# Layer-norm row statistics taken at the end of the layer ahead instead of at the start of the norm

### What is the reference?

```python
def _layernorm(x, axis=-1, eps=1e-05):
    m = jnp.mean(x, axis=axis, keepdims=True)
    v = jnp.var(x, axis=axis, keepdims=True)
    return (x - m) / jnp.sqrt(v + eps)
...
    x = _layernorm(x + _L0_attn_ref(...), axis=-1)   # gated delta rule, 32 value heads
    x = _layernorm(x + _L0_xattn_ref(...), axis=-1)  # SmoothQuant experts
    x = _layernorm(x + _L0_ffn_ref(...), axis=-1)    # mixture of 16 experts and a shared one
    x = _layernorm(x + _L1_attn_ref(...), axis=-1)   # linear attention
    x = _layernorm(x + _L1_xattn_ref(...), axis=-1)  # cross attention, 16 heads
    x = _layernorm(x + _L1_ffn_ref(...), axis=-1)    # SwiGLU on dequantised weights
```

### What was edited?

The statistics have one buffer for the whole program, and `take_stats` fills it for the tiles it is given. The delta and the expert layer take the statistics of all eight tiles behind their last additions, the linear layer those of tiles 0 to 6, the cross layer those of tiles 0 to 5. `layer_norm` takes only those left. The norms behind quant and swiglu are as before.

```diff
+        self.stats = self.sb("ln_stats", [P, NT, 6])
+    def take_stats(self, dve, *tiles):
+        for t in tiles:
+            last_ins = dve.bn_stats(self.stats[:, t, :], self.x_res[:, t, :])
+        return last_ins
...
-def layer_norm(k, block, own, load=None, then=None):
+def layer_norm(k, block, own, load=None, then=None, left=range(NT)):
...
-    stats = k.sb(f"ln_stats{n}", [P, NT, 6], ctx=own)
...
+        if left:
+            steps.done(dve, k.take_stats(dve, *left))
         for t in range(NT):
-            last_ins = dve.bn_stats(stats[:, t, :], k.x_res[:, t, :])
-        steps.done(dve, last_ins)
-        for t in range(NT):
-            last_ins = dve.bn_aggr(mv[:, t, :], stats[:, t, :])
+            last_ins = dve.bn_aggr(mv[:, t, :], k.stats[:, t, :])
...
 (delta)
-            def add_out(t):
+            def add_out(t, last):
                 for b in range(B):
                     dve.wait_ge(y_done, t * B + b + 1)
                     xr = k.x_res[:, 2 * b:2 * b + 2, :].rearrange("p t d -> p (t d)")
                     dve.tensor_tensor(xr, xr, bank(b), ALU.add).then_inc(x_added, 1)
+                    if last:
+                        dve.wait_ge(x_added, (t + 1) * B + b + 1)
+                        done = k.take_stats(dve, 2 * b, 2 * b + 1)
+                if last:
+                    done.then_inc(stats_taken, 1)
+                    dve.wait_ge(stats_taken, 1)
...
 (quant)
-        layer_norm(k, block, own, load_first, then=weight_maxima)
+        layer_norm(k, block, own, load_first, then=weight_maxima, left=())
...
 (expert, add(half))
                     dve.tensor_tensor(at, at, ps[:, bank, :], ALU.add).then_inc(added, 1)
+                for bank in (2 * half, 2 * half + 1):
+                    dve.wait_ge(added, bank + 1)
+                    done = k.take_stats(dve, 2 * bank, 2 * bank + 1)
+                k.steps.done(dve, done)
...
 (linear)
-        layer_norm(k, block, own, load_first)
+        layer_norm(k, block, own, load_first, left=())
...
             def add(t):
+                if t:
+                    dve.wait_ge(added, t)
+                    k.take_stats(dve, t - 1)
                 dve.wait_ge(y_ready, t + 1)
...
 (cross)
-        layer_norm(k, block, own, load_first)
+        layer_norm(k, block, own, load_first, left=(NT - 1,))
...
             def rest():
                 copy_out(G - 1, B - 1)
+                k.take_stats(dve, *range(2 * (B - 2)))
                 add_out(G - 1, B - 2)
+                dve.wait_ge(y_added, G * B - 1)
+                k.steps.done(dve, k.take_stats(dve, 2 * (B - 2), 2 * (B - 2) + 1))
                 add_out(G - 1, B - 1)
...
 (swiglu)
-        layer_norm(k, block, own, load_first)
+        layer_norm(k, block, own, load_first, left=(NT - 2, NT - 1))
```

More of the change, by code:

```diff
@@ L280, in delta_layer @@
             sem(n) for n in ("decay_sum", "decay_ready", "kk0_ready", "cross_ready", "bi0_ready", "kk1_ready", "bm_ready"))
+        stats_taken = sem("stats_taken")
         blk_stored, inv_stored, ut_loaded = sem("blk_stored"), sem("inv_stored"), sem("ut_loaded")
@@ L1210, in turn @@
                     invert_blocks(n)
-                add_out(t)
+                add_out(t, last=not more)
             for zero in (*Xs, *UTs, U_second, parts):
```

### Where does the old version spend its time?

One profiled execution on the slowest core, in us unless ns is written; L12 is line 12 of the kernel. 1 busy time (PEld: TensorE's weight loads), 2 busy tenths in 40 slices (PEclk: granted clock), 3 DMA queues, 4 the chain that ended last, 5 costly groups with the idle time before them and its releaser, 6 DMA issues. The chain is left out here.

```text
span 1891.5 us, 29233 instructions
## 1 busy us (share of the span) xinstructions
PE 1738.3 (92%) x9804; PEld 1215.0 (64%) x9804; DVE 1246.6 (66%) x3267; ACT 1008.1 (53%) x2326; POOL 129.7 (7%) x121
## 2 busy tenths in 40 slices
PE   6799999999999999999999756999999899999897
PEld 3577667667776776776677644555554567767654
DVE  5788888888888888888888666222224554544535
ACT  5677777677777777777777344111112344444411
POOL 1001001100101110011101000000000000000000
PEclk8999999999999999999999787999999999999999
DMA  2101110110111011111101101133231100000010
GB/s 92 34 13 30 40 28 19 35 40 16 29 37 41 10 32 41 17 29 36 40 14 18 21 34 40 50 97 88 86 97 42 42 28 15 14 28 0 20 42 31
DMA packets 136436, 69.25 MB, mean 37 GB/s; under 512 B 110064, under 2 KB 118768, under 8 KB 136048
## 3 DMA queue, kind: packets, MB, share of 16 engines
q1 hardware_dynamic: 136304, 67.51, 13.9%
HBM read 60.06 MB, written 7.41 MB: 36 GB/s over the span
## 5 line engine op out<-in xcount | busy, mean ns | idle before, releaser
L448 PE MATMUL ps<-xT,w_in 128*128 128x512 f32 x512 | 232.7, 603 | 12.4 <-DMA w_in<-in_w_in 7.3
L1592 PE MATMUL ps<-xT,m_w 128*128 128x512 f32 x400 | 182.6, 600 | 1.1 <-ACT xT L157 1.1
L448 PEld LDWEIGHTS ps<-xT,w_in 128*128 128x128 f32 x512 | 95.5, 193 | 117.9 <-issue 110.5
L999 DVE SCALAR_TENSOR_TENSOR conv<-raw,conv_cur,conv 128x1020 f32<-128x1020 f32 (+2 forms) x96 | 122.4, 1276 | 43.5 <-ACT conv L757 41.2
L1629 ACT ACTIVATE m_sg<-ps 128x512 f32<-128x512 f32 x50 | 29.9, 597 | 222.2 <-PE ps L1592 222.2
L1672 DVE TENSOR_TENSOR m_mid<-ps,m_weight 128x512 f32<-128x512 f32 x44 | 30.4, 692 | 165.4 <-PE ps L1592 165.4
L1592 PEld LDWEIGHTS ps<-xT,m_w 128*128 128x128 f32 x400 | 76.9, 193 | 77.2 <-issue 74.8
L476 PE MATMUL ps<-w_z,xT 128*128 128x256 f32 x512 | 123.6, 379 | 0.0
L999 DVE SCALAR_TENSOR_TENSOR vT<-raw,conv_cur,vT 128x1020 f32<-128x1020 f32 (+2 forms) x96 | 122.1, 1272 | 1.7
L636 PE MATMUL ps<-w_out,E 128*128 128x256 f32 x512 | 116.4, 381 | 0.0
L1037 DVE SCALAR_TENSOR_TENSOR Bm<-ps,c_neg,E 128x128 f32<-128x128 f32 x256 | 77.6, 345 | 51.7 <-PE ps L523 45.1
(11 more groups left out here) (296 smaller groups left out, 3739.2 us busy)
## 6 DMA issues: line engine op xcount, KB each, us to landing
m_w<-in_m_w SPq DMA_DIRECT2D x25, 384.0 KB, 3.4
w_in<-in_w_in SPq DMA_DIRECT2D x16, 512.0 KB, 4.0
m_weight<-m_comb_rows SPq DMA_DIRECT2D x20, 256.0 KB, 4.5
x_w<-in_x_w SPq DMA_DIRECT2D x8, 640.0 KB, 3.8
w_z<-in_w_in SPq DMA_DIRECT2D x16, 256.0 KB, 3.1
w_out<-in_w_out SPq DMA_DIRECT2D x16, 256.0 KB, 3.0
d_blocks_out<-blk_uu SPq DMA_DIRECT2D x16, 256.0 KB, 2.0
f_raw<-in_f_w SPq DMA_DIRECT2D x8, 384.0 KB, 3.0
```

Of the source, the lines that this page charges most:

```text
L448: done = pe.matmul(ps[:, 2 * (ct % 2) + h, :], w_in[:, c, ct * P:(ct + 1) * P], k.xT[:, c, h * 512:(h + 1) * 512], start=c == 0, stop=c == ...
L999: ins = dve.scalar_tensor_tensor(to, src, conv_cur[:, w:w + 1], to, ALU.mult, ALU.add)
L1592: done = pe.matmul(ps[:, 4 + 2 * half + m, :], w_gu[q][:, m, c, :], k.xT[:, c, half * HALF:(half + 1) * HALF], start=c == 0, stop=c == KT - 1)
```

### What were the times without the change?

| | before |
|---|---|
| median of 3 runs | 1885.48 us (1884.57 to 1889.94) |
| profiled execution, its own time | 1893.28 us |
| span of the profile | 1891.5 us |
| busy PE / DVE / ACT | 1738.3 (92%) / 1246.6 (66%) / 1008.1 (53%) us |
| granted TensorE clock, mean | 0.973 |
| `bn_stats` (L121) | 48, first at 1111.7, last at 1883.8 us, median 409 ns |

### What happened to the run time?

New time over old: 1.0021, so close to no change.

The changed kernel takes 1889.8 us (median of 20 runs, 1888.2 to 1891.4), the kernel before 1885.5 us (20 runs, 1882.8 to 1890.8). The ratio is 1.0021, 95% interval [1.0014, 1.0028], which is 4.0 us slower (2.6 to 5.3). The forecast was 1886.4 us, 1 us slower than before.

A forecast was written before the change was run, and what follows sets the result against it. The norm's chain (statistics, aggregation, root, normalisation, transposes) was taken to bound the layer borders. Terms of 0.8 us faster, 1.5 slower, even and 0.3 slower made about 1 us slower than 1885.5: 1886.4 us, range 1882.5 to 1890.0.

The forecast's parts named there:

- The keep-busy products cap the gain: At block starts: TensorE's four keep-busy products (3.67 us) stay, so transposes start at most 0.83 us earlier; quant may gain 1.9.
- Delta to quant: Delta layer's end: idle time hides six of eight statistics, the last two cost 0.8 us; net 0.8 us faster.
- Expert to linear: Expert layer's end: statistics meet 0.55 us of idle time, block starts 2.3 us later, 0.83 given back; 1.5 us slower.
- what the norm gives back: At the start of the linear layer's block: 0.83 us given back against the later start.
- a falling clock: At the borders: TensorE idles longer, its clock stays low for tens of microseconds, 1892 us; over 0.3% slower had chance 0.07.
- Linear to cross: Linear layer's loop: 0.34 us more per tile against 0.17 idle loses 0.8 us over four tiles, 0.83 given back; even.
- Cross to swiglu: Cross layer's end: six statistics against about 1 us idle lose 1.1 us, 0.83 given back; 0.3 us slower.

### Why the change made the kernel slower, and the prediction too small

**The main cause.** Two costs of 2 to 3 us each, only one of which was forecast. First, the new buffer: 192 bytes per partition ahead of the delta layer's buffers. With that buffer alone and every statistic left in the norm the kernel took 1887.8 us against 1885.6 (ratio 1.0018 [1.0009, 1.0027]); with a buffer of 256 bytes 1885.2 against 1885.4 (1.0004 [0.9994, 1.0014]); and the change with its statistics laid over unused columns of the constants, so that no layer's buffer moved, took 1887.7 us against 1889.8 with the buffer. Second, the expert layer's eight statistics, taken where VectorE had little or no idle time: 2.44 us between the two traces, and with them back in the norm the changed kernel took 1887.55 us, 2.3 us less. With both taken out it took 1884.9 us, ratio to before 0.9996 [0.9987, 1.0005]: no loss is left. The four kernels were timed in different sets of runs, in which the kernel before took 1885.4 to 1885.6 us; without the buffer the change alone is not clear of noise (ratio to before 1.0006 [0.9997, 1.0015]).

**Where the placement cost lies.** The delta layer's last output products start at 1099.6, 1100.1 and 1099.0 us in three traces with the buffer of 192 bytes, and at 1095.4 to 1098.0 us in six with the buffers in place or moved by 256 bytes. VectorE's total wait for `U`, a matrix that the DMA engines bring back from DRAM block by block in each of the 16 turns, is 16.6 to 17.7 us in the three, 14.2 to 16.5 us in the six. The trace of the kernel before is the exception, with 18.5 us and 1102.8 us; that execution took 1893.3 us, longer than all timed ones. With one trace of each kernel and the two ranges almost touching, the wait for `U` is the likely place and not a shown one. The Trainium skill, "DMA: Bandwidth & Descriptors", section "How a descriptor splits into AXI transactions", says that a descriptor not starting at a multiple of 256 bytes spends extra beats. A shift by 256 bytes keeps each start as far from such a multiple as it was, and it was free (1.0004), so the runs do not speak against it. Whether the shift by 192 bytes adds beats depends on where each buffer stood before, which no run here shows. So alignment is a guess, and whether it is the addresses of `U`, of the blocks or of other buffers stays open.

**The keep-busy products cap the gain: nearly right as a bound on the start, too small as a price.** The prediction had the transposes start at most 0.83 us earlier after a block's start, since TensorE's four unused products ahead of them stay, and took that as the gain. They do start right behind the keep-busy products (from 4.49 to 3.51 us after the start of the cross layer's block, 0.98 us and so 0.15 more than the bound). But all tiles were normalised by then or nearly, so the 16 transposes took 1.91 us instead of 2.71, no longer held to VectorE's pace, and ScalarE's copies closed up too. At the linear-to-cross border the gain was 1.37 us.

**Delta to quant, forecast 0.8 us faster.** At the border itself it held: the last two statistics delay the block by 1.0 us (0.8 forecast), and the first reduction on the new `xT` comes 0.84 us earlier. It would have come earlier still, but VectorE then waited 0.84 us for the load of `q_wT`, which starts with the block; the prediction had no such wait. The kernel as a whole did not show the gain. With the delta layer's statistics alone taken early the kernel took 1885.65 us against 1884.7 (ratio 1.0007 [0.9998, 1.0016]), so the effect lies between 0.4 us faster and 3.0 us slower. What may hide the gain is TensorE's clock: the stretch from there to the end of the expert layer took 333.4 to 333.7 us in three traces and 335.6 to 337.6 us in seven, the latter with one more fall to 1.2 GHz at the expert layer's start (eight products of 512 columns took 6.68 us there in the changed kernel, 3.68 us in a trace without the fall). Of kernels with the early delta statistics all five traces were long ones, of kernels without them two of five. That is a leaning, not a proof, and why the early statistics should bring the fall about is not shown.

**Expert to linear, forecast 1.5 us slower, measured 2.44.** The later start was right (2.3 forecast, 2.13 measured). The term that was mis-sized is what the norm gives back, 0.83 us forecast and less than nothing at the transposes' start: TensorE had idled 3.97 us instead of 1.86, its granted clock was at half (0.51) in the block's first products, and the keep-busy products took 5.37 us instead of 3.67. So the transposes started 5.20 us after the block's start, before 4.50, and their quicker run (1.91 us for 2.70) made up for only 0.4 of those 0.7 us. The prediction had named a falling clock as its way to a slower kernel, but with tens of microseconds at half clock; here it was 1.7 us at one border. The Trainium skill, "TensorE: Matmul & The Clock Gate", Part 1, says that the idle engine is gated to half rate and that activity releases it; by that rule the longer idle time is what costs here, and the trace agrees.

**Linear to cross, forecast even, measured 1.4 us faster.** The step that failed is that 0.34 us more per tile against 0.17 us of idle time costs the loop 0.8 us (over four tiles these numbers make 0.7). The additions kept their spacing of 1.55 us, so it cost nothing: the instructions around the statistics ran closer together. From an addition to the next tile's first instruction it was 0.47 us before and 0.38 with the statistics.

**Cross to swiglu, forecast 0.3 us slower, measured 0.5 faster.** The block started 0.63 us later after the last `x_oT` copy, not 1.1, and the norm gave back 1.1 us instead of 0.83; a load of the scales (VectorE idle for 1.47 us) then capped it. With the linear and the cross layer's statistics alone taken early the kernel took 1883.8 us against 1884.7 (ratio 0.9992 [0.9983, 1.0001], so 0.2 us slower to 3.2 us faster); the traces' 1.4 and 0.5 us would make 1.9.

**The sum.** Placement 2.1 or so, expert 2.4, delta about 0.9, linear -1.4, cross -0.5 make 3.5 us, against 4.0 measured (2.6 to 5.3); the terms come partly from medians and partly from two traces. The forecast of 1 us slower had the right side and a quarter of the size. The time fell inside the stated range (1882.5 to 1890.0 us), 0.2 us below its upper end, and that owes something to luck: the range was not drawn for the largest error, that a new buffer ahead of others costs nothing, a term that did not appear at all. At the borders the cost at the expert layer was forecast too small and the gains at the linear and cross layers too small as well, and these errors nearly cancelled.

### What carries over to other kernels?

Work moved out of a stage's start helps only where it meets idle time in the stage ahead: here it did in the linear and cross layers, and hardly in the expert layer, where 2.8 us of statistics delayed the next stage by 2.13 us and TensorE's clock fell besides. What it frees in the next stage can be capped by a load that starts with that stage (0.84 us in quant, 1.47 us in swiglu). A persistent buffer placed ahead of others moves every address behind it; when a change adds one, time the buffer alone, or give it a length that was measured to cost nothing (here 256 bytes, in the kernel before). And before comparing two traces, hold each profiled execution's own time against its timed runs: here the trace of the faster kernel had the longer span.

### What did the runs show that was not expected?

- A buffer of 192 bytes per partition that only the norms touch cost 2.2 us of 1886 (1887.8 against 1885.6); one of 256 bytes cost nothing that the runs resolve (1885.2 against 1885.4).
- The half clock comes in stretches whose pattern differs between executions with the same instructions up to there. The stretch from the delta layer's end to the expert layer's end took 333.5, 333.4, 333.7, 335.9 and 336.3 us in five kernels whose code there is the same but for where the statistics lie.
- TensorE idle for 1.9 us ahead of a block kept 2.4 GHz for its first products (3.67 us for four), idle for 4.0 us it did not (5.37 us). The kernel before has the same at the start of its expert layer: 5.61 us idle, and the four took 6.17 us.
- Products of 16 columns one behind the other, with TensorE busy throughout, were followed by a fall to 1.2 GHz in seven of ten traces and not in the other three.
